# A two-tile start, a table load moved behind the first query copy, and a reordered middle in a one-core attention and deformable-convolution kernel

## The chip, the cores and the metric

One core of one Trainium2 chip. The metric is the device time of one execution in microseconds (us). In the text PE is TensorE (matrix products and transposes), DVE is VectorE, ACT is ScalarE, POOL is GpSimd, and SP only issues DMAs. Each of the five runs its own list of instructions in order, and they wait for each other by semaphores.

## What is computed

Two residual blocks on an image x of 64 x 64 pixels with 64 channels, all in fp32. Each normalises x over 32 groups of channels first (`_gn`). The first block is attention along one image axis with a gate:

```python
x = (msa - mu) * rsqrt(var + 1e-05) * ln_g + ln_b
q = (x @ Wq).reshape(B, N, L, N_HEAD, D_HID) * scaling
k = (x @ Wk).reshape(B, N, L, N_HEAD, D_HID)
v = (x @ Wv).reshape(B, N, L, N_HEAD, D_HID)
gate = jax.nn.sigmoid(x @ Wg + bg)
attn = softmax(einsum('bqihd,bkihd->bihqk', q, k), axis=-1)
out = einsum('bihqk,bkihd->bqihd', attn, v).reshape(B, N, L, HD)
return (gate * out) @ Wo + bo
```

The second block is a deformable 3 x 3 convolution: an ordinary convolution gives each pixel 27 numbers (two offsets and a mask for each of nine taps), the image is sampled bilinearly at the shifted taps, weighted by the mask, and multiplied by the kernel.

## The kernel before, in words

The 4096 pixels are cut into 32 tiles of 128. The program has a start, 33 steps of the first block, a middle, and 34 steps of the second block. The order on every engine is written out by hand, with one `body(t, u)` per engine and block; a step t works on tile t at its front and on tiles t-1 to t-5 behind it.

**The start.** The image is loaded, its group statistics are taken, and `ab` (scale and shift of each channel) comes out on VectorE. PE fills the time before that with warm-up products (`warm_up(WARM_FIRST[3])`, L1076). Then VectorE makes the normalised tiles `Y` by two passes (`y_here`, L720: times the scale, plus the shift), takes the layer norm's statistics of each tile (`measured`, L731, one BN_STATS a tile; `averaged`, L737, one BN_AGGR a tile), ScalarE takes the square root (`lroot`, L571), VectorE inverts it (L768) and writes the normalised tile `xh` (`normed`, L759). The root is taken by ScalarE for the first `PRE` = 4 tiles. Tiles 4 to 7 (`PRE2` = 8) have `Y` from VectorE as well, all later ones from GpSimd (`ys`, L422), and their roots come from Newton steps on GpSimd (`roots`, L400).

**A step of the first block.** PE transposes `xh` (L1129), VectorE writes it to `xT` (L810), PE multiplies it by the weights of queries, keys and gate (L1172, six products into banks 0 and 1). ScalarE copies queries and keys out (`qk`, L584) and takes Tanh of the gate (`tg`, L586). PE makes the scores S (L1143), waits for both `tg` and makes the values V (L1153), which land beside the gate in the same two banks; ScalarE copies them out (`vv`, L596). Only then may PE start the projection of the next tile. Beside that VectorE takes the largest score and subtracts it (L817, L820), ScalarE takes Exp (L605), and at the front of the next step but one PE transposes the result (`softmax_T`, L1099). So on PE, step by step, the order is: softmax_T(t-2), transpose of xh(t), S(t-1), V(t-1), products with the values, projection(t). ScalarE has to load Tanh's tables once before the first `tg`, and it does so by a one-element Tanh (`warm`, L573).

**The middle.** PE computes the offset convolution in two halves (`convolve`, L1240). Each half is copied out by ScalarE and VectorE (`offsets_T`, L657 and L937), transposed by PE (`offsets`, L1254) and copied again (`offsets`, L661 and L941). VectorE turns the offsets of a few tiles into hat weights (`weigh_lines`, L879, in groups listed in `HATS`) and one tile's hats into a sparse weight matrix `ws` (`windowed`, L918, which PE waits for); PE transposes that in nine turns (`tables_T`, L1261), ScalarE copies it out (`tables`, L639). A check that no offset reaches too far goes through VectorE and PE to the word `beyond` (L976), which all engines read before they branch into the second block's steps.

**A step of the second block.** PE: `tables_T(t)`, `samples(t-1)` (L1269, with a window of the image that SP has loaded into `win`), the convolution of tile t-2 (L1293). ScalarE copies tables and samples, VectorE prepares the next `ws` and adds the result (`finish`, L932). SP loads the window of tile j when the samples of tile j-4 are done, and stores results at the end.

Of the kernel before, what the change touches and what calls it, by code (L numbers as in the profile page):

```python
# [42 lines left out]
WARM_FIRST = (10, 0, 0, 21)  # L43
# [4 lines left out]
def build(nc, x, ln_g, ln_b, Wq, Wk, Wv, Wg, bg, Wo, bo, kern, bias, okern, obias, out):  # L48
    with ExitStack() as ctx:
# [174 lines left out]
        PRE, PRE2 = 4, 8  # L224
# [9 lines left out]
        HATS = [(0, 2), (2, 4)] + [(j, j + 4) for j in range(4, NT, 4)]  # L234
# [15 lines left out]
        def columns_of(ap, r, s_):  # L250

            return ap[:].rearrange("p (r q s i) f -> p r s i q f", r=2, q=4, s=2)[:, r, s_]

# [130 lines left out]
        def _(pool):  # L384
# [37 lines left out]
            def ys(first):  # L422

                shape = [P, CHUNK, C]
                at = slice(first, first + CHUNK)
                nc.gpsimd.tensor_tensor(Y[:, at], tiles(X, first, first + CHUNK), ab[:, 0, 0].unsqueeze(1).to_broadcast(shape), ALU.mult).then_inc(S["ytmp_ok"], 1)
                pool.wait_ge(S["ytmp_ok"], (first - PRE2) // CHUNK + 1)
                nc.gpsimd.tensor_tensor(Y[:, at], Y[:, at], ab[:, 1, 0].unsqueeze(1).to_broadcast(shape), ALU.add).then_inc(S["y_ok"], 1)
# [6 lines left out]
            pool.wait_ge(S["ab_ok"], 1)  # L435
            roots(0)
# [119 lines left out]
        def _(act):  # L556
# [13 lines left out]
            act.wait_ge(S["bn_ok"], 1)  # L570
            nc.scalar.activation(lroot[:, 0:PRE], mv[:, 0:PRE, 1], ACT.Sqrt, bias=eps[:, 0:1]).then_inc(S["lroot_ok"], 1)  # L571

            nc.scalar.activation(warm[:], eps[:], ACT.Tanh)  # L573
            act.wait_ge(S["w_in"], 16 * N_W)
# [4 lines left out]
            def body(t, u):  # L579
                if live(t, 1):  # L580
                    j, b = t - 1, (u - 1) % 2
                    act.wait_ge(S["proj_ok"], j + 1)
                    past(act, S["S_ok"], j - 1)
                    nc.scalar.activation(qk[:, b].rearrange("p i a t -> p i (a t)"), qk_ps, ACT.Copy).then_inc(S["qk_ok"], 1)  # L584
                    for a in (1, 0):
                        nc.scalar.activation(tg[:, j, a], bank[a][:, 2 * P:3 * P], ACT.Tanh, bias=bgh[:, a:a + 1], scale=0.5).then_inc(S["tg_ok"], 1)  # L586
# [58 lines left out]
            def body(t, u):  # L645
                if live(t, 0) and t > 2:
                    tables(t, u % 2)
                if live(t, 1):
                    j, b = t - 1, (u - 1) % 2
                    act.wait_ge(S["smp_ps"], j + 1)  # L650
                    past(act, S["z_ok"], j - 1)
                    for h in range(2):
                        i = nc.scalar.activation(smp[:, b, :, 32 * h:32 * h + 32], bank[3 + h][:, 0:KS * 32].rearrange("c (m n) -> c m n", n=32), ACT.Copy)  # L653
                    i.then_inc(S["smp_ok"], 1)
# [15 lines left out]
            offsets_T(1)  # L670
            tables(0, 0)
# [28 lines left out]
        def _(dve):  # L700
# [28 lines left out]
            y_here(0, PRE, 0)  # L729
# [14 lines left out]
            def seeds(n, step0, step1):  # L744
# [3 lines left out]
                for step in range(step0, step1):  # L748
                    if step == 0:
                        dve.wait_ge(S["bn_ok"], 2 if n == 0 else 2 + [last for first, last in STATS_AT.values()].index(r1) + 1)  # L750
# [14 lines left out]
            measured(0, 0, PRE)  # L765
            averaged(0, 0, PRE)
            dve.wait_ge(S["lroot_ok"], 1)
            nc.vector.reciprocal(rstd[:, 0:PRE], lroot[:, 0:PRE]).then_inc(S["lstd_ok"], 1)  # L768
            dve.wait_ge(S["lstd_ok"], 1)
# [25 lines left out]
            def body(t, u):  # L795
                if t < PRE:
                    normed(t, u % 2)
                if t == 1:
                    y_here(PRE, PRE2, 1)
                if t == 2:  # L800
                    averaged(1, PRE, PRE2)
                    seeds(0, 0, 3)
# [8 lines left out]
                if t == 1:  # L811
                    measured(1, PRE, PRE2)
# [12 lines left out]
                if t in STATS_AT:  # L825
                    first, last = STATS_AT[t]
                    dve.wait_ge(S["y_ok"], (last - 1 - PRE2) // CHUNK + 1)
                    measured(list(STATS_AT).index(t) + 2, first, last)
                    averaged(list(STATS_AT).index(t) + 2, first, last)
# [121 lines left out]
            offsets_T(1)  # L951
# [95 lines left out]
        def _(pe):  # L1047
# [221 lines left out]
            def samples(j, b, w):  # L1269
                pe.wait_ge(S["wsT_ok"], j * 3 + 3)  # L1270
                pe.wait_ge(s_win[w], windows_in(j, w))
                past(pe, S["smp_ok"], j)
                for s_ in range(SUB):
                    for g in range(2):
                        i = nc.tensor.matmul(  # L1275
                            bank[3 + s_ // 4][C * g:C * g + C, 0:KS * 32].rearrange("c (m n) -> c m n", n=32)[:, :, s_ % 4 * SH:s_ % 4 * SH + SH],
# [28 lines left out]
            convolve(1, (1, 2, 3, 5, 6, 7, 8)).then_inc(S["off_ps"], 1)  # L1305
            tables_T(0, 0)
            offsets(1)
# [63 lines left out]
```

## Time and profile before

| | us |
|---|---|
| median of 3 runs | 260.36 (259.97 to 260.48) |
| the profiled execution | 260.48 |
| its span in the trace | 258.7 |
| PE busy | 237.4 (92%) |
| DVE busy | 180.8 (70%) |
| ACT busy | 170.2 (66%) |
| POOL busy | 69.0 (27%) |

The profiled execution's own time holds 1.8 us outside its span. Times in rows are counted from the span's start. A row of the timeline gives the start, the duration, the engine, the source line and the operation with its tiles and shapes; behind it in brackets stands the idle time of the engine just before it and what ended that. A busy share is an average over stages with different limits, so the stage that a change touches has to be read by itself.

### The profile page before, as it was taken

To read this page: it belongs to the slowest core of one execution; us is meant where nothing else is said; L and a number is where in the kernel's file an instruction comes from. 1 tells how busy PE (TensorE), PEld (TensorE's weight loads), DVE (VectorE), ACT (ScalarE), POOL (GpSimd) and SP (SyncE) were. 2 spreads that over 40 slices of the span, in tenths; PEclk is the share of its full clock that TensorE was granted. 3 is DMA by queue.
4 is the path that set the end of the run, shared out by engine and by line. 5 is a ranking of instruction groups with operands and counts; after the bars stand their busy time and mean duration, and the time that the engine had idled before them with its cause. 6 is when DMAs were issued, how large, how long until landed. Compare 5 with 4: busy or idle time off the path is not lost.

```text
span 258.7 us, 13382 instructions
## 1 busy us (share of the span) xinstructions
PE 237.4 (92%) x5566; PEld 203.6 (79%) x5566; DVE 180.8 (70%) x643; ACT 170.2 (66%) x411; POOL 69.0 (27%) x231
## 2 busy tenths in 40 slices
PE   6798989999999999999998998789999999999974
PEld 6486777887878887888877776679999989898863
DVE  0477889888888887877776559767768495766510
ACT  1546768787778877877876616556676666666651
POOL 2004948700498407943324500000000000000000
PEclk9999999999999999999999999999999999999998
DMA  7730000001000020000100223222322232222334
GB/s 131 101 71 8 4 4 6 3 3 33 16 3 6 4 40 8 4 5 15 34 6 3 38 54 107 88 87 86 96 92 89 87 101 86 89 87 86 103 103 90
DMA packets 23991, 13.43 MB, mean 52 GB/s; under 512 B 19642, under 2 KB 19898, under 8 KB 23930
## 3 DMA queue, kind: packets, MB, share of 16 engines
q1 hardware_dynamic: 20618, 11.88, 17.5%
q10 hardware_dynamic: 3312, 0.69, 1.7%
q8 instruction: 45, 0.74, 1.2%
q14 instruction: 16, 0.13, 0.2%
HBM read 10.20 MB, written 2.34 MB: 48 GB/s over the span
## 4 chain that ended last, share of the span: by engine, by line
PE 70%; DVE 12%; DMA 7%; issue 5%; ACT 4%; SPq 0%; DVEq 0%; ACTq 0%
PE psum L1275 12%; PE psum L1266 11%; PE psum L1172 9%; PE psum L1143 6%; PE psum L1293 6%; PE psum L1099 5%; PE psum L1093 4%; DMA win<-padded 4%; PE psum L1153 4%; PE psum L1083 4%; ACT vv L596 3%; DMA X<-in_x 3%; DVE mx L817 2%; PE psum L1250 2%; PE psum L1051 2%
## 5 line engine op out<-in xcount | busy, mean ns | idle before, releaser
L643 ACT ACTIVATE wsT<-psum 128x512 f32<-128x512 f32 (+1 forms) x96 | 40.2, 492 | 17.1 <-PE psum L1266 17.0
L1275 PE MATMUL psum<-wsT,win 128*64 128x72 f32 x1024 | 39.1, 229 | 2.2 <-DMA win<-padded 1.1
L1266 PE MATMUL psum<-ident,ws 128*128 128x128 f32 x288 | 38.4, 279 | 2.9 <-DVE ws L916 2.3
L1275 PEld LDWEIGHTS psum<-wsT,win 128*64 128x64 f32 x1024 | 34.8, 137 | 7.9 <-issue 6.9
L913 DVE TENSOR_TENSOR ws<-tg 128x144 f32<-128x144 f32 (+2 forms) x192 | 37.4, 266 | 0.3 <-issue 0.2
L1266 PEld LDWEIGHTS psum<-ident,ws 128*128 128x128 f32 x288 | 30.9, 141 | 5.7 <-DVE ws L916 3.9
L653 ACT ACTIVATE smp<-psum 128x288 f32<-128x288 f32 x64 | 22.8, 408 | 17.7 <-PE psum L1275 15.7
L1172 PE MATMUL psum<-xT,wqkg 64*128 64x128 f32 x384 | 30.1, 287 | 3.9 <-ACT vv L596 3.6
L934 DVE TENSOR_TENSOR SQ<-psum,Y 128x64 f32<-128x64 f32 x32 | 7.2, 224 | 32.7 <-PE psum L1293 32.6
L1172 PEld LDWEIGHTS psum<-xT,wqkg 64*128 64x128 f32 x384 | 24.8, 187 | 6.6 <-issue 5.7
L605 ACT ACTIVATE pr<-pr 128x512 f32<-128x512 f32 x32 | 20.2, 630 | 12.7 <-DVE pr L820 12.7
L817 DVE TENSOR_REDUCE mx<-psum 128x8 f32<-128x512 f32 x32 | 22.1, 692 | 6.9 <-PE psum L1143 6.6
L1293 PE MATMUL psum<-kwd,smp 128*64 128x64 f32 x640 | 24.6, 222 | 0.9 <-issue 0.7
L1293 PEld LDWEIGHTS psum<-kwd,smp 128*64 128x64 f32 x640 | 21.9, 138 | 1.2 <-issue 0.9
L820 DVE TENSOR_TENSOR pr<-psum,mx 128x512 f32<-128x512 f32 x32 | 22.1, 692 | 1.1
L596 ACT ACTIVATE vv<-psum 128x256 f32<-128x256 f32 x32 | 12.3, 383 | 15.1 <-PE psum L1153 15.1
L1107 PE MATMUL psum<-vv,pT 64*64 64x33 f32 x1024 | 20.9, 218 | 0.5 <-issue 0.4
L1107 PEld LDWEIGHTS psum<-vv,pT 64*64 64x64 f32 x1024 | 20.0, 135 | 1.3 <-issue 0.9
L1099 PE MATMUL psum<-ident,pr 128*128 128x128 f32 x128 | 19.3, 274 | 0.8 <-ACT pr L605 0.8
L586 ACT ACTIVATE tg<-psum,bgh 128x128 f32<-128x128 f32 x64 | 19.8, 364 | 0.0
L584 ACT ACTIVATE qk<-psum 128x512 f32<-128x512 f32 x32 | 18.6, 581 | 1.3 <-PE psum L1172 1.3
L1143 PEld LDWEIGHTS psum<-qk 32*64 32x64 f32 x1024 | 12.5, 132 | 8.5 <-issue 8.2
(158 smaller groups left out, 393.3 us busy)
## 6 DMA issues: line engine op xcount, KB each, us to landing
win<-padded SPq DMA_DIRECT2D x32, 128.0 KB
win<-padded SPq DMA_DIRECT2D x32, 124.0 KB
out<-SQ SPq DMA_DIRECT2D x6, 128.0 KB, 5.3
padded<-X SPq DMA_DIRECT2D x42, 16.0 KB
X<-in_x SPq DMA_DIRECT2D x2, 256.0 KB, 5.8
X<-in_x ACTq DMA_DIRECT2D x2, 256.0 KB, 5.8
padded<-X SPq DMA_DIRECT2D x16, 14.0 KB
out<-SQ SPq DMA_DIRECT2D x2, 96.0 KB, 2.4
```

The costliest lines, as they stand in the source:

```text
L643: nc.scalar.activation(turned_at(b, a), bank[a][:, 0:len(TURNS[a]) * P].rearrange("s (m n) -> s m n", n=64), ACT.Copy).then_inc(S["wsT_ok" ...
L653: i = nc.scalar.activation(smp[:, b, :, 32 * h:32 * h + 32], bank[3 + h][:, 0:KS * 32].rearrange("c (m n) -> c m n", n=32), ACT.Copy)
L817: nc.vector.tensor_reduce(mx[:, b].rearrange("p (h a) -> p h a", h=4), sc, AX.X, ALU.max).then_inc(S["mx_ok"], 1)
L820: nc.vector.tensor_tensor(pr[:, b].rearrange("p (a h k) -> p h a k", a=2, k=64), sc, mx[:, b].rearrange("p (h a) -> p h a", h=4).unsqueeze ...
L913: i = nc.vector.tensor_tensor(to, across.unsqueeze(3).to_broadcast([P, 3, TX, n]), down[:, :, y0:y0 + n].unsqueeze(2).to_broadcast([P, 3, ...
L1099: i = nc.tensor.transpose(pT_ps[:, hp * P:hp * P + P], pr[:, j % 2, hp * P:hp * P + P], ident[:])
L1107: i = nc.tensor.matmul(o_ps[64 * lh:64 * lh + 64, h2, hp * VW:(hp + 1) * VW], pT[rows_, j % 2, hp * P + lh * 64:hp * P + lh * 64 + 64], vv ...
L1143: i = nc.tensor.matmul(s_ps[toks, h, a * 64:a * 64 + 64], qk[rows_, b, 0, a, toks], qk[rows_, b, 1, a, toks], start=True, stop=True, tile_ ...
L1172: i = nc.tensor.matmul(bank[r][:, a * P:a * P + P], wqkg[rows_, a], xT[rows_, u % 4], start=True, stop=True)
L1266: i = nc.tensor.transpose(bank[a][:, n * P:n * P + P], ws[:, b, k], ident[:])
L1275: i = nc.tensor.matmul(bank[3 + s_ // 4][C * g:C * g + C, 0:KS * 32].rearrange("c (m n) -> c m n", n=32)[:, :, s_ % 4 * SH:s_ % 4 * SH + S ...
L1293: i = nc.tensor.matmul(bank[6 + b][64 * h:64 * h + 64, 0:C], smp[:, b, at], kwd[:, k], start=(n == 0), stop=(n == LO - 1))
```

## The change

It has five parts, all of them in the start, the middle and the last step.

1. `HEAD` = 2 splits the first four tiles: `Y`, statistics, root and inverse are made for tiles 0 and 1 first, and for tiles 2 and 3 in steps 0 to 2. `Y` of tiles 4 to 7 moves from VectorE to GpSimd (`ys(PRE)`). Four warm-up products of 21 go.
2. ScalarE copies the first tile's queries and keys (`queries(0, 0)`) after the second root and ahead of the load of Tanh's tables. The wait for the weights' DMAs on ScalarE goes; PE waits for them ahead of the first transpose.
3. The second half's copy `offT` of the row r = 0 moves from VectorE to ScalarE, and on PE `offsets(1)` stands ahead of `tables_T(0, 0)`.
4. The hats of tiles 4 to 7 are made in two groups of two tiles.
5. The last tile's samples go to banks 0 and 1, without the wait for the copy of the samples before them.

```diff
-WARM_FIRST = (10, 0, 0, 21)
+WARM_FIRST = (10, 0, 0, 17)
...
-        PRE, PRE2 = 4, 8
+        HEAD, PRE, PRE2 = 2, 4, 8
...
-        HATS = [(0, 2), (2, 4)] + [(j, j + 4) for j in range(4, NT, 4)]
+        HATS = [(0, 2), (2, 4), (4, 6), (6, 8)] + [(j, j + 4) for j in range(8, NT, 4)]
...
+        def samples_at(j):
+            return 0 if j == NT - 1 else 3
...
             pool.wait_ge(S["ab_ok"], 1)
+            ys(PRE)
             roots(0)
...
-            act.wait_ge(S["bn_ok"], 1)
-            nc.scalar.activation(lroot[:, 0:PRE], mv[:, 0:PRE, 1], ACT.Sqrt, bias=eps[:, 0:1]).then_inc(S["lroot_ok"], 1)
+            def queries(j, b):
+                act.wait_ge(S["proj_ok"], j + 1)
+                past(act, S["S_ok"], j - 1)
+                nc.scalar.activation(qk[:, b].rearrange("p i a t -> p i (a t)"), qk_ps, ACT.Copy).then_inc(S["qk_ok"], 1)
+
+            for n, (first, last) in enumerate(((0, HEAD), (HEAD, PRE))):
+                act.wait_ge(S["bn_ok"], n + 1)
+                nc.scalar.activation(lroot[:, first:last], mv[:, first:last, 1], ACT.Sqrt, bias=eps[:, 0:1]).then_inc(S["lroot_ok"], 1)
+
+            queries(0, 0)
             nc.scalar.activation(warm[:], eps[:], ACT.Tanh)
-            act.wait_ge(S["w_in"], 16 * N_W)
...
-                        i = nc.scalar.activation(smp[:, b, :, 32 * h:32 * h + 32], bank[3 + h][:, 0:KS * 32].rearrange("c (m n) -> c m n", n=32), ACT.Copy)
+                        i = nc.scalar.activation(smp[:, b, :, 32 * h:32 * h + 32], bank[samples_at(j) + h][:, 0:KS * 32].rearrange("c (m n) -> c m n", n=32), ACT.Copy)
...
             offsets_T(1)
+            nc.scalar.activation(offT[:, 0, 1], bank[6][:, 0:256], ACT.Identity, bias=obc[:, 0:1]).then_inc(S["offT_d"], 1)
             tables(0, 0)
...
-            y_here(0, PRE, 0)
+            y_here(0, HEAD, 0)
...
-            measured(0, 0, PRE)
-            averaged(0, 0, PRE)
-            dve.wait_ge(S["lroot_ok"], 1)
-            nc.vector.reciprocal(rstd[:, 0:PRE], lroot[:, 0:PRE]).then_inc(S["lstd_ok"], 1)
-            dve.wait_ge(S["lstd_ok"], 1)
+            measured(0, 0, HEAD)
+            averaged(0, 0, HEAD)
+
+            def inverted(n, first, last):
+                dve.wait_ge(S["lroot_ok"], n + 1)
+                nc.vector.reciprocal(rstd[:, first:last], lroot[:, first:last]).then_inc(S["lstd_ok"], 1)
+                dve.wait_ge(S["lstd_ok"], n + 1)
+
+            inverted(0, 0, HEAD)
...
             def body(t, u):
+                if t == HEAD:
+                    inverted(1, HEAD, PRE)
                 if t < PRE:
                     normed(t, u % 2)
+                if t == 0:
+                    y_here(HEAD, PRE, 1)
                 if t == 1:
-                    y_here(PRE, PRE2, 1)
+                    measured(1, HEAD, PRE)
+                    averaged(1, HEAD, PRE)
...
                 if t == 1:
-                    measured(1, PRE, PRE2)
+                    dve.wait_ge(S["y_ok"], 1)
+                    measured(2, PRE, PRE2)
...
             windowed(0, 0)
-            offsets_T(1)
             windowed(1, 1)
...
                 pe.wait_ge(s_win[w], windows_in(j, w))
-                past(pe, S["smp_ok"], j)
+                if j < NT - 1:
+                    past(pe, S["smp_ok"], j)
...
             convolve(1, (1, 2, 3, 5, 6, 7, 8)).then_inc(S["off_ps"], 1)
+            offsets(1)
             tables_T(0, 0)
-            offsets(1)
             tables_T(1, 1)
```

Counts of semaphores that only follow from this (`bn_ok`, `y_ok`, `ytmp_ok`) are left out. Line numbers below are those of each program's own text.

ScalarE at the start, from the group root's `broot` to the first tile's values `vv`. Before:

```order
L568 ACTIVATE broot<-gvar 128x32
L571 ACTIVATE lroot<-mv,eps 128x4
L573 ACT_TABLE_LOAD
L573 ACTIVATE warm<-eps 128x1
L575 ACTIVATE bgh<-bgr 128x2
L584 ACTIVATE qk<-psum 128x512
L586 ACTIVATE tg<-psum,bgh 128x128 x2
L596 ACTIVATE vv<-psum 128x8x32
```

With the change:

```order
L574 ACTIVATE broot<-gvar 128x32
L583 ACTIVATE lroot<-mv,eps 128x2 x2
L579 ACTIVATE qk<-psum 128x512
L586 ACT_TABLE_LOAD
L586 ACTIVATE warm<-eps 128x1
L587 ACTIVATE bgh<-bgr 128x2
L597 ACTIVATE tg<-psum,bgh 128x128 x2
L607 ACTIVATE vv<-psum 128x8x32
```

The load, the one-element Tanh and the copy of the gate's bias stood ahead of the first `qk` and now stand between it and the first `tg`; the root is in two pieces ahead of `qk`.

VectorE from `ab` to the second `xT`. Before:

```order
L718 SCALAR_TENSOR_TENSOR ab<-gst,ab 128x64
L722 TENSOR_TENSOR Y<-X,ab 128x256
L726 TENSOR_TENSOR Y<-Y,ab 128x256
L734 BN_STATS bst<-Y 128x6 x4
L741 BN_AGGR mv<-bst 128x2 x4
L768 RECIPROCAL rstd<-lroot 128x4
L762 TENSOR_SCALAR xh<-Y,mv,rstd 128x128
L810 TENSOR_SCALAR xT<-psum,lng,lnb 128x128
L762 TENSOR_SCALAR xh<-Y,mv,rstd 128x128
L722 TENSOR_TENSOR Y<-X,ab 128x256
L726 TENSOR_TENSOR Y<-Y,ab 128x256
L810 TENSOR_SCALAR xT<-psum,lng,lnb 128x128
```

With the change, from `Y` on:

```order
L734 TENSOR_TENSOR Y<-X,ab 128x128
L738 TENSOR_TENSOR Y<-Y,ab 128x128
L746 BN_STATS bst<-Y 128x6 x2
L753 BN_AGGR mv<-bst 128x2 x2
L782 RECIPROCAL rstd<-lroot 128x2
L774 TENSOR_SCALAR xh<-Y,mv,rstd 128x128
L734 TENSOR_TENSOR Y<-X,ab 128x128
L738 TENSOR_TENSOR Y<-Y,ab 128x128
L831 TENSOR_SCALAR xT<-psum,lng,lnb 128x128
L774 TENSOR_SCALAR xh<-Y,mv,rstd 128x128
L746 BN_STATS bst<-Y 128x6 x2
L753 BN_AGGR mv<-bst 128x2 x2
```

Two passes of `Y` now stand between the first `xh` and the first `xT`, and the second tile's `xh` is followed by the statistics of tiles 2 and 3, which the second root waits for. On GpSimd two passes `Y<-X,ab` and `Y<-Y,ab` of 128x256 (L431, L433) come to stand at the very front, released by `ab`.

PE in the middle, from the second half of the offset convolution (`img,wofs`) on; `ident,ws` are the turns of `tables_T`, `wsT,win` the samples. Before:

```order
L1250 MATMUL psum<-img,wofs 32x256 x56
L1266 MATMUL psum<-ident,ws 128x128 x9
L1258 MATMUL psum<-ident,offT 128x128 x4
L1266 MATMUL psum<-ident,ws 128x128 x9
L1275 MATMUL psum<-wsT,win 64x9x8 x16
L1266 MATMUL psum<-ident,ws 128x128 x9
```

With the change:

```order
L1271 MATMUL psum<-img,wofs 32x256 x56
L1279 MATMUL psum<-ident,offT 128x128 x4
L1287 MATMUL psum<-ident,ws 128x128 x18
L1297 MATMUL psum<-wsT,win 64x9x8 x16
L1287 MATMUL psum<-ident,ws 128x128 x9
L1297 MATMUL psum<-wsT,win 64x9x8 x16
```

The four transposes of the second half's offsets moved ahead of the first tile's table turns, and wait there for both copies `offT`, which ScalarE now makes one behind the other.

## Rows read from the trace of the kernel before

**Rows 1.** Page, part 4: the chain that ended last, by engine

```profile
PE 70%; DVE 12%; DMA 7%; issue 5%; ACT 4%; SPq 0%; DVEq 0%; ACTq 0%
```

**Rows 2.** Timeline, ScalarE from the first root to the first gate: start, us, engine, line

```profile
15.24 0.30 ACT L571 ACTIVATE lroot<-mv,eps 128x4 f32<-128x4 f32 x1 [2.87 <-DVE mv L741]
15.56 1.28 ACT L573 ACT_TABLE_LOAD   x1
...
16.96 0.19 ACT L575 ACTIVATE bgh<-bgr 128x2 f32<-128x2 f32 x1
...
18.15 0.60 ACT L584 ACTIVATE qk<-psum 128x512 f32<-128x512 f32 x1 [1.00 <-PE psum L1172]
...
18.65 0.62 ACT L586 ACTIVATE tg<-psum,bgh 128x128 f32<-128x128 f32 x2
```

**Rows 3.** Timeline, PE: warm-ups, second projection, first softmax transposes

```profile
11.27 4.91 PE L1051 MATMUL psum<-ident,mean_of 128*128 128x128 f32 x42
...
20.36 0.94 PE L1172 MATMUL psum<-xT,wqkg 64*128 64x128 f32 x12
...
21.64 0.63 PE L1099 MATMUL psum<-ident,pr 128*128 128x128 f32 x4 [0.34 <-ACT pr L605]
```

**Rows 4.** Timeline, VectorE from the first tiles' `Y` to the first `xT`

```profile
13.14 0.42 DVE L722 TENSOR_TENSOR Y<-X,ab 128x256 f32<-128x256 f32 x1
...
14.12 0.61 DVE L734 BATCH_NORM_STATS2 bst<-Y 128x6 f32<-128x64 f32 x4
14.77 0.38 DVE L741 BATCH_NORM_AGGREGATE mv<-bst 128x2 f32<-128x6 f32 x4
...
15.79 0.35 DVE L762 TENSOR_SCALAR xh<-Y,mv,rstd 128x128 f32<-128x128 f32 x1
...
16.62 0.41 DVE L810 TENSOR_SCALAR xT<-psum,lng,lnb 128x128 f32<-128x128 f32 x1 [0.49 <-PE psum L1129]
```

**Rows 5.** Timeline, VectorE in a later step that takes statistics of two tiles

```profile
36.13 0.34 DVE L734 BATCH_NORM_STATS2 bst<-Y 128x6 f32<-128x64 f32 x2
...
36.51 0.25 DVE L741 BATCH_NORM_AGGREGATE mv<-bst 128x2 f32<-128x6 f32 x2
```

**Rows 6.** Groups by line, POOL: its pass of `Y` over four tiles (busy us, mean ns)

```profile
L426 POOL TENSOR_TENSOR Y<-X,ab 128x256 f32<-128x256 f32 x6 | 4.4, 726 | 0.0
```

**Rows 7.** Timeline, the end of the first block: POOL beside VectorE

```profile
143.88 0.32 POOL L507 TENSOR_TENSOR Y<-X,biasb 128x64 f32<-128x64 f32 x1
143.92 0.42 DVE L855 TENSOR_TENSOR x31g<-X 128x128 f32<-128x128 f32 x1
...
144.27 0.28 DVE L855 TENSOR_TENSOR x31g<-x31sq 128x128 f32<-128x128 f32 x1
```

**Rows 8.** Timeline, the middle: offset copies, transposes, table turns

```profile
155.80 0.47 ACT L659 ACTIVATE offT<-psum,obc 128x256 f32<-128x256 f32 x1 [2.76 <-PE psum L1250]
155.80 0.48 DVE L939 TENSOR_SCALAR offT<-psum,obc 128x256 f32<-128x256 f32 x1
...
155.84 1.20 PE L1266 MATMUL psum<-ident,ws 128*128 128x128 f32 x9
...
156.88 0.60 PE L1258 MATMUL psum<-ident,offT 128*128 128x128 f32 x4
...
160.88 1.20 PE L1266 MATMUL psum<-ident,ws 128*128 128x128 f32 x9 [0.62 <-DVE ws L916]
```

**Rows 9.** Timeline, hats of two tiles, of four, and the table turns behind them

```profile
152.72 0.56 DVE L890 TENSOR_TENSOR tg<-off,taps 128x108 f32<-128x108 f32 x2
...
165.05 0.90 DVE L890 TENSOR_TENSOR tg<-off,taps 128x216 f32<-128x216 f32 x2 [1.12 <-issue]
...
169.13 1.20 PE L1266 MATMUL psum<-ident,ws 128*128 128x128 f32 x9 [1.65 <-DVE ws L916]
...
172.00 1.20 PE L1266 MATMUL psum<-ident,ws 128*128 128x128 f32 x9
```

**Rows 10.** Timeline, PE: the last tile's samples

```profile
252.60 1.22 PE L1275 MATMUL psum<-wsT,win 128*64 128x72 f32 x32 [1.09 <-DMA win<-padded]
```

More of the change, by code:

```diff
@@ L426, in ys @@
                 nc.gpsimd.tensor_tensor(Y[:, at], tiles(X, first, first + CHUNK), ab[:, 0, 0].unsqueeze(1).to_broadcast(shape), ALU.mult).then_inc(S["ytmp_ok"], 1)
-                pool.wait_ge(S["ytmp_ok"], (first - PRE2) // CHUNK + 1)
+                pool.wait_ge(S["ytmp_ok"], (first - PRE) // CHUNK + 1)
                 nc.gpsimd.tensor_tensor(Y[:, at], Y[:, at], ab[:, 1, 0].unsqueeze(1).to_broadcast(shape), ALU.add).then_inc(S["y_ok"], 1)
@@ L581, in body @@
                     j, b = t - 1, (u - 1) % 2
-                    act.wait_ge(S["proj_ok"], j + 1)
-                    past(act, S["S_ok"], j - 1)
-                    nc.scalar.activation(qk[:, b].rearrange("p i a t -> p i (a t)"), qk_ps, ACT.Copy).then_inc(S["qk_ok"], 1)
+                    if j > 0:
+                        queries(j, b)
                     for a in (1, 0):
@@ L749, in seeds @@
                     if step == 0:
-                        dve.wait_ge(S["bn_ok"], 2 if n == 0 else 2 + [last for first, last in STATS_AT.values()].index(r1) + 1)
+                        dve.wait_ge(S["bn_ok"], 3 if n == 0 else 3 + [last for first, last in STATS_AT.values()].index(r1) + 1)
                         nc.vector.tensor_scalar(var, var, EPS, None, ALU.add).then_inc(S["seed"], 1)
@@ L795, in body @@
             def body(t, u):
+                if t == HEAD:
+                    inverted(1, HEAD, PRE)
                 if t < PRE:
                     normed(t, u % 2)
+                if t == 0:
+                    y_here(HEAD, PRE, 1)
                 if t == 1:
-                    y_here(PRE, PRE2, 1)
+                    measured(1, HEAD, PRE)
+                    averaged(1, HEAD, PRE)
                 if t == 2:
-                    averaged(1, PRE, PRE2)
+                    averaged(2, PRE, PRE2)
                     seeds(0, 0, 3)
@@ L826, in body @@
                     first, last = STATS_AT[t]
-                    dve.wait_ge(S["y_ok"], (last - 1 - PRE2) // CHUNK + 1)
-                    measured(list(STATS_AT).index(t) + 2, first, last)
-                    averaged(list(STATS_AT).index(t) + 2, first, last)
+                    dve.wait_ge(S["y_ok"], (last - 1 - PRE) // CHUNK + 1)
+                    measured(list(STATS_AT).index(t) + 3, first, last)
+                    averaged(list(STATS_AT).index(t) + 3, first, last)
                 if t in SEEDS_AT:
@@ L1275, in samples @@
                         i = nc.tensor.matmul(
-                            bank[3 + s_ // 4][C * g:C * g + C, 0:KS * 32].rearrange("c (m n) -> c m n", n=32)[:, :, s_ % 4 * SH:s_ % 4 * SH + SH],
+                            bank[samples_at(j) + s_ // 4][C * g:C * g + C, 0:KS * 32].rearrange("c (m n) -> c m n", n=32)[:, :, s_ % 4 * SH:s_ % 4 * SH + SH],
                             win[:, w, s_ * C:s_ * C + C],
```

## The prediction

> **What bounds the kernel now.** I read the page's chain of waits first: PE holds 70% of it, VectorE 12%, ScalarE 4% [rows 1]. So in most of the run an edit is worth something only if PE starts sooner. Then I read the timeline at the three places that the change touches, asking there which wait ends last.
>
> At the start the load of Tanh's tables lies free of charge: it runs from 15.56 to 16.84, the bias copy behind it ends at 17.15, and ScalarE then still waits 1.00 us for the first projection before `qk` at 18.15 [rows 2]. Behind `qk` two branches run side by side. One goes through the scores, VectorE and Exp to the first softmax transposes. The other goes through the gate (`tg`), the values V(0), their copy, and the second projection, since V(0) waits for both `tg` and projection(1) for the copy of V(0). On PE projection(1) stands ahead of the softmax transposes: it runs from 20.36 to 21.30, and PE then waits 0.34 us for Exp until 21.64 [rows 3]. So the reader should see that the gate's branch has only 0.34 us of slack.
>
> In the middle PE waits for VectorE's `ws`: 0.62 us ahead of the third tile's turns, 1.65 us ahead of the fifth's [rows 8, 9]. In the last step PE waits 1.09 us for the last window's DMA [rows 10].
>
> **Part 1, two tiles first.** Two passes of `Y` go from 256 columns to 128: 0.42 us each [rows 4] against 0.28 us for a pass of that width [rows 7], so 0.28 us for both. Statistics: 0.61 to 0.34; averages: 0.38 to 0.25 [rows 4, 5]. Together 0.68 us: `xh(0)` would end at 15.46 in place of 16.14. The 17 warm-ups take 17/21 of 4.91, so 3.97 us, and end at 15.25 [rows 3]; PE is ready, and dropping four costs nothing.
>
> Two things take from the 0.68. First, GpSimd's passes for tiles 4 to 7 (0.73 us each [rows 6]) now start with `ab`, beside VectorE's second pass of `Y`. Such a pair stands in the trace once: VectorE's 128-column pass over two operands in SBUF took 0.42 us beside a GpSimd pass of 0.32 us, and 0.28 us alone right after [rows 7]. That is 0.14 us for 0.32; scaled to 0.73 it is 0.32 us. The bounds are 0 and 0.62 (GpSimd holding VectorE off from 13.42, the end of its first pass, for a whole pass, with VectorE's second one due 0.11 later: between L722's end at 13.56 and the statistics at 14.12 lie 0.56 us, and 0.42 of that is a pass). I take 0.32, by the nearest row. Second, `Y` of tiles 2 and 3 now stands ahead of `xT(0)`: two passes of 0.28 and their gaps, 0.64 us, where VectorE waited 0.49 us for PE [rows 4], so 0.15 us. `xT(0)` comes at 16.62 - 0.68 + 0.32 + 0.15 = 16.41.
>
> **Part 2, `qk` ahead of the load.** `qk` now stands behind the second root. From the start of `xT(0)` that takes xT 0.41, xh(1) 0.35, two statistics 0.34, two averages 0.25 and the root 0.30 [rows 2, 4, 5], 1.65 us and with small gaps 1.73; `qk` used to follow `xT(0)` after 1.53 (16.62 to 18.15). So `qk` starts at 18.14, where it was, and the gain of part 1 is used up. It ends at 18.74. Now the load, the one-element Tanh and the bias copy stand behind it: 15.56 to 17.15, 1.59 us [rows 2], plus 0.07 for the semaphore. `tg` starts at 20.40 in place of 18.65, **1.75 us later**. V(0), its copy and projection(1) keep their distances, so projection(1) runs from 22.11 to 23.05. The softmax transposes stand behind it and start at 23.05 in place of 21.64: **+1.41 us** (1.75 less the 0.34 of slack). From there on the steps are a chain of the same instructions, so I carry the 1.41 through the first block. The bounds of the port put it between 1.09 and 1.71.
>
> A rule bears on the size of this. In the row the bias copy starts 0.12 us after the load's end, with the Tanh between them [rows 2], so the load costs its 1.28 us and no more. The Trainium skill (ScalarE: Activation LUTs, What ACT_TABLE_LOAD costs) adds a drain of about 1380 ns to every switch of table sets; by it the sum would be 1.38 us greater. The trace disagrees, and I go by the row.
>
> **Parts 3 and 4, the middle.** VectorE loses one `offT` of 0.48 us, but ScalarE makes it as a second copy behind its own, 0.47 us and some 0.4 of that not overlapped: ready near 156.65 in place of 156.28 [rows 8]. PE's four transposes wait for it, and the first tile's turns wait behind them: start at about 156.65 + 0.13 + 0.52 = 157.30 in place of 155.84, +1.46 us. ScalarE's table copies, the second tile's turns and the first samples follow that. Ahead of the third tile's turns PE had 0.62 us to spare [rows 8], so the lateness there is 0.84 us, and it reaches the check `beyond` and the branch through the samples that stand between.
>
> Behind the branch the hats of two tiles take less: from their first instruction to the turns behind them 152.72 to 155.84, 3.12 us, with `finish` 3.26; for four tiles 165.05 to 169.13, 4.08 us [rows 8, 9]. So the fifth tile's turns start at 165.05 + 0.84 + 3.26 = 169.15: +0.02. But now the next two tiles' hats lie ahead of the sixth tile's `ws`: VectorE, free 0.1 us before the turns, needs 3.26 us again, PE only 2.87 (169.13 to 172.00 [rows 9]). So the sixth tile's turns are late by 0.02 + 3.16 - 2.87, about **+0.3 us**. The bounds: -0.5 if the transposes cost PE nothing (0.82 less for the hats, 0.3 back), +0.6 if the two offT copies do not overlap and the gaps add up.
>
> **Part 5, the last samples.** Nothing: the last wait there is the window's DMA [rows 10], whose issue follows the samples of tile 27 and so moves with them. Some of the 1.09 us would come free only if the window came sooner.
>
> **The sum.** 1.41 + 0.3 + 0 = 1.7 us on the profiled execution's 260.48; the median of the three runs, 260.36, lies 0.12 below it. On the median that is 262.1 us. With the bounds of the port (1.09 to 1.71) and of the middle, taking its near half (-0.2 to +0.5), this case reaches from 261.2 to 262.6.
>
> **The rivals.**
> - *GpSimd shuts VectorE out for its whole pass.* Then part 1 gains only 0.06 and the sum is 0.3 us greater: 262.4. For it: VectorE did wait beside GpSimd [rows 7]; against: for less than half of GpSimd's pass there. The Trainium skill (SBUF — State Buffer, Who interferes with whom) says that an operation with two inputs in SBUF fully blocks behind a GpSimd instruction that reads SBUF. That two tiles first then gain nothing is also the way in which the change would not do what it says. Chance 0.2.
> - *Not slower: the gate's branch is not on the path.* If V(0) came less than 0.34 us late, the softmax transposes would still wait for Exp, and the scores' branch would set the time. Without the port's wait that one is 0.32 us earlier, with 0.3 lost in the middle: 260.3 us. For it: the chain of waits before does go through the scores. It decides at 0.34 us of lateness; against it stands the order, with 1.59 us between `qk` and `tg`. Chance 0.1.
> - *The middle gains.* The turns wait in PE's slack and the shorter hats count in full: -0.5 there, 261.3 us. Against: 1.46 us of lateness over 0.62 of slack. Chance 0.1.
> - *The last window comes sooner* than its samples need it, and the removed wait was the one that counted: up to 1.09 less, 261.0 us. Against: rows 10 name the DMA. Chance 0.05.
> - *TensorE's clock falls* while PE waits for `tg`. PE waited 1.65 us ahead of the fifth tile's turns, and these took 1.20 us as did the next [rows 9], so a wait of this size does not show it. About a projection's 0.94 us more, 263.0. Chance 0.03.
>
> **How the numbers follow.** The forecast has 0.52. Its own range is 261.2 to 262.6; to hold 8 in 10 I go down past the middle's and the last window's gain, short of the not-slower case, and a little up: 260.7 to 262.7. A measurement of this kernel can tell about 0.2%, 0.52 us, from no change. Faster by more than that (below 259.84) needs the second rival and the middle's or the window's gain with it: 0.06. Within it: 0.09, most of the second rival and a piece of the fourth. Slower: 0.85.
>
> **What would show it.** Right: on ScalarE the load stands behind the first `qk`, `tg` starts near 20.4, PE is idle ahead of V(0) for well over 1 us, projection(1) starts near 22.1 and the softmax transposes follow it without a wait for Exp. The second pass of `Y` on VectorE takes 0.4 to 0.9 us, not 0.28. The first tile's turns start some 1.5 us later against the end of the convolution, the sixth's about 0.3. The last samples still wait for the window. Wrong: `tg` within 0.4 us of 18.65; a second projection that does not set the softmax transposes; steps behind it that take the 1.4 us back; or a gap ahead of the last samples that has gone.

## The result, and the profile after

| kernel | median us | executions | ratio to the kernel before, 95% interval |
|---|---|---|---|
| before | 260.42 | 4 | |
| the change | 263.67 (262.08 to 264.35) | 4 | 1.0096 [1.0058, 1.0135] |

The change is slower, and its median lies 1.6 us above the forecast of 262.1 and 1.0 above the end of the range. The ratio is an estimate of its own, with its interval, and not the quotient of the two medians. The four executions differ in their mean granted TensorE clock: 262.08 us came with a clock of 1.000, the other three (263.53 to 264.35) with 0.990 to 0.992. The profiled one took 263.53 us, 261.8 of it the span, at 0.992.

Executions also differ in when the image and its statistics are ready, before anything that the change does on VectorE or ScalarE: in the fourteen profiles of this page VectorE's first pass of `Y` starts between 12.96 and 13.47 us. Where a few tenths matter below, places in the start are therefore counted from that pass; in the kernel before it stands at 13.14 [rows 4].

The timeline of the change's start on three engines (start in us, duration in us, engine, line, operation, and in brackets the idle time ahead and what ended it):

```profile
13.16 0.28 DVE L734 TENSOR_TENSOR Y<-X,ab 128x128 f32<-128x128 f32 x1
13.32 0.73 POOL L431 TENSOR_TENSOR Y<-X,ab 128x256 f32<-128x256 f32 x1 [10.97 <-DVE ab L730]
13.55 0.65 DVE L738 TENSOR_TENSOR Y<-Y,ab 128x128 f32<-128x128 f32 x1
...
16.41 0.41 DVE L831 TENSOR_SCALAR xT<-psum,lng,lnb 128x128 f32<-128x128 f32 x1
...
17.65 0.30 ACT L583 ACTIVATE lroot<-mv,eps 128x2 f32<-128x2 f32 x1 [2.39 <-DVE mv L753]
17.86 0.60 ACT L579 ACTIVATE qk<-psum 128x512 f32<-128x512 f32 x1
...
18.47 1.28 ACT L586 ACT_TABLE_LOAD   x1
...
19.88 0.19 ACT L587 ACTIVATE bgh<-bgr 128x2 f32<-128x2 f32 x1
20.09 0.63 ACT L597 ACTIVATE tg<-psum,bgh 128x128 f32<-128x128 f32 x2
20.77 0.45 PE L1174 MATMUL psum<-wv,xT 64*64 64x128 f32 x8 [1.78 <-ACT tg L597]
...
21.82 1.41 PE L1193 MATMUL psum<-xT,wqkg 64*128 64x128 f32 x12
23.16 1.11 PE L1120 MATMUL psum<-ident,pr 128*128 128x128 f32 x4
...
26.33 0.94 PE L1193 MATMUL psum<-xT,wqkg 64*128 64x128 f32 x12 [0.17 <-ACT vv L607]
27.48 0.63 PE L1120 MATMUL psum<-ident,pr 128*128 128x128 f32 x4 [0.21 <-ACT pr L616]
```

Read it from the load. It ran from 15.56 to 16.84 beneath an idle ScalarE [rows 2]; now it stands behind `qk`, from 18.47 to 19.75, and `tg` starts at 20.09 in place of 18.65. PE waits 1.78 us for it. So far the forecast's path is there. Then come two durations that it did not have: projection(1) takes 1.41 us and the softmax transposes 1.11, where before the same instructions took 0.94 and 0.63 [rows 3]. The busy times by stretch tell why (columns: PE, its weight loads, VectorE, ScalarE, GpSimd, then the granted clock as a share of 2.4 GHz, and DMA):

```profile
18.00:19.00 1.00, 1.00 (x37) 0.68 (x35) 0.89 (x5) 0.98 (x2) 0.00 (x0) 1.00 0.16 27
19.00:20.00 1.00, 0.00 (x0) 0.00 (x0) 0.89 (x3) 0.99 (x3) 0.00 (x0) 1.00 0.14 33
20.00:21.00 1.00, 0.23 (x8) 0.21 (x8) 0.96 (x5) 0.69 (x3) 0.00 (x0) 1.00 0.06 16
21.00:22.00 1.00, 1.00 (x14) 0.73 (x8) 0.79 (x7) 0.71 (x2) 0.03 (x1) 1.00 0.00 0
22.00:22.50 0.50, 0.50 (x8) 0.50 (x9) 0.00 (x0) 0.19 (x1) 0.37 (x2) 0.62 0.00 0
22.50:25.50 3.00, 3.00 (x53) 2.33 (x54) 0.65 (x2) 1.64 (x4) 2.14 (x11) 0.50 0.00 0
25.50:26.00 0.50, 0.50 (x40) 0.50 (x32) 0.47 (x2) 0.20 (x1) 0.41 (x3) 0.96 0.00 0
```

PE stood still from 19 to 20 and was busy 0.23 us of the next one. It was back at work when the clock fell: in the stretch from 22.50 to 25.50 it is 0.50, the lower of the two levels, 1.2 GHz. PE is then busy without a pause, because everything on it takes longer.

The middle and the last samples, timeline of the change:

```profile
158.12 0.47 ACT L670 ACTIVATE offT<-psum,obc 128x256 f32<-128x256 f32 x1 [2.77 <-PE psum L1271]
158.50 0.47 ACT L682 ACTIVATE offT<-psum,obc 128x256 f32<-128x256 f32 x1
...
159.01 0.66 PE L1279 MATMUL psum<-ident,offT 128*128 128x128 f32 x4 [1.00 <-ACT offT L682]
159.50 1.15 PE L1287 MATMUL psum<-ident,ws 128*128 128x128 f32 x9
...
166.70 0.14 DVE L997 TENSOR_SCALAR beyond<-far 1x1 int32<-1x1 f32 x1
...
171.09 1.20 PE L1287 MATMUL psum<-ident,ws 128*128 128x128 f32 x9 [0.70 <-DVE ws L938]
...
174.06 1.20 PE L1287 MATMUL psum<-ident,ws 128*128 128x128 f32 x9
...
255.23 1.22 PE L1297 MATMUL psum<-wsT,win 128*64 128x72 f32 x32 [1.15 <-DMA win<-padded]
```

The second offset copy of the convolution starts 2.32 us later than before (155.80 [rows 8]); that is what the start and the first block have cost, to some 0.6 us: of the programs that are the kernel before's up to here, two of the experiments below, hats_only and middle_tail, have this copy at 155.24 and 155.34 in their profiles, with the clock up. Against that copy the first turns are late by 1.34 us (159.50 - 158.12 against 155.84 - 155.80), but the sixth tile's turns are early by 0.26 (15.94 against 16.20 [rows 8, 9]). PE's wait ahead of the fifth tile's turns is down from 1.65 to 0.70. Yet the last samples are 0.31 us late against the copy (97.11 against 96.80), and they still wait for the window, 1.15 us [rows 10].

### The profile page after: what moved, and what is told of

Same layout as the page of the kernel before. It is cut to its first block, busy times and chain, and to the rows that moved or that the text cites. A ratio compares the mean times of both kernels' runs of the same rounds, so it can differ in the third digit from the quotient of the medians.

```text
span 261.8 us, 13377 instructions
## 1 busy us (share of the span) xinstructions
PE 237.0 (91%) x5558; PEld 203.0 (78%) x5558; DVE 181.1 (69%) x648; ACT 171.0 (65%) x413; POOL 70.5 (27%) x233
## 4 chain that ended last, share of the span: by engine, by line
PE 69%; DVE 10%; DMA 7%; ACT 6%; issue 5%; SPq 0%; DVEq 0%; ACTq 0%
PE psum L1297 13%; PE psum L1287 12%; PE psum L1193 9%; PE psum L1164 6%; PE psum L1315 6%; PE psum L1120 5%; PE psum L1114 4%; DMA win<-padded 4%; PE psum L1174 4%; PE psum L1104 4%; ACT vv L607 4%; PE psum L1271 3%; DMA X<-in_x 3%; DVE mx L839 2%; PE psum L1150 1%
## 5 line engine op out<-in xcount | busy, mean ns | idle before, releaser
L1128 PE MATMUL psum<-vv,pT 64*64 64x33 f32 x1024 | 20.0, 217 | 0.0
```

The source lines that it names most:

```text
L1128: i = nc.tensor.matmul(o_ps[64 * lh:64 * lh + 64, h2, hp * VW:(hp + 1) * VW], pT[rows_, j % 2, hp * P + lh * 64:hp * P + lh * 64 + 64], vv ...
```

## Experiments

The twelve runs together; the last column counts executions whose mean granted clock was 0.994 or less. The kernel before had 14 such of 76 in the same jobs.

| run | median us | ratio to before, interval | clock 0.994 or less |
|---|---|---|---|
| change_again | 263.34 | 1.0123 [1.0086, 1.0159] | 4 of 6 |
| fill | 261.97 | 1.0053 [1.0034, 1.0071] | 0 of 8 |
| load_late | 263.35 | 1.0126 [1.0087, 1.0165] | 5 of 6 |
| late_fill | 262.59 | 1.0076 [1.0055, 1.0097] | 0 of 6 |
| tanh_first | 264.27 | 1.0108 [1.0066, 1.0149] | 5 of 6 |
| pool_waits | 264.10 | 1.0117 [1.0086, 1.0149] | 4 of 6 |
| start_only | 263.43 | 1.0103 [1.0065, 1.0140] | 5 of 6 |
| middle_tail | 260.65 | 1.0011 [0.9992, 1.0030] | 2 of 12 |
| hats_only | 260.76 | 0.9998 [0.9971, 1.0025] | 2 of 12 |
| offsets_only | 260.94 | 1.0014 [0.9989, 1.0038] | 4 of 12 |
| newton | 261.31 | 1.0030 [1.0007, 1.0052] | 1 of 12 |
| newton_start | 261.24 | 1.0010 [0.9990, 1.0030] | 2 of 12 |

**Which part of the change.** start_only is the change with the middle and last samples of before, middle_tail the kernel before with those of the change:

```diff
-        HATS = [(0, 2), (2, 4), (4, 6), (6, 8)] + [(j, j + 4) for j in range(8, NT, 4)]
+        HATS = [(0, 2), (2, 4)] + [(j, j + 4) for j in range(4, NT, 4)]
...
```

> The changed kernel with the middle and the last step as before (hats of four tiles, the offset copy on VectorE, the old order on TensorE, the old banks). Theory: the loss is all in the start, so 0.3 above the changed kernel: 262.4 at a clock of 1.00, near 264 with a fallen clock. Rival (the middle loses too): below the changed kernel by 0.3 or more.

> The kernel before with the change's middle and last step alone (two-tile hats, the offset copy on ScalarE, the transposes first, the last samples in banks 0 and 1). Theory: 0.3 below the kernel before, near 260.1, clock 1.00, and the last samples still wait about 1.1 us for their window. Rival of the prediction (the middle loses 0.3): 260.7. Rival (the last samples' wait was the one that counted): 259.3 or less.

The loss is in the start: 263.43 us with it alone, 260.65 without it. The 0.3 us that either theory gave the middle cannot be told in these times.

**The clock.** fill is the change with seven products on a bank that nobody reads, where PE waits for the first gate:

```diff
+                if t == 1:
+                    warm_up(7, 7)
                 if live(t, 1):
                     j = t - 1
                     pe.wait_ge(S["tg_ok"], 2 * j + 2)
```

> The changed kernel with seven more warm-up products on TensorE between the first tile's scores and its values, where TensorE stood idle for 1.78 us. Theory (the load of Tanh's tables holds the values back, and TensorE's wait for it lets the granted clock fall): the granted clock stays at 1.00 in every run, the first softmax transposes come near 22.8 and the second ones near 26.3 in place of 27.48, and the time is 262.1, some 1.2 to 1.6 below the changed kernel. Rival (the clock falls for another reason, such as the four warm-ups that went, or falls by itself): the clock falls as before and the time stays near 263.7.

The first pass of `Y` and PE's rows in the timeline of fill:

```profile
13.28 0.28 DVE L734 TENSOR_TENSOR Y<-X,ab 128x128 f32<-128x128 f32 x1
...
19.05 1.83 PE L1072 MATMUL psum<-ident,mean_of 128*128 128x128 f32 x14
20.89 0.45 PE L1176 MATMUL psum<-wv,xT 64*64 64x128 f32 x8
...
21.94 0.94 PE L1195 MATMUL psum<-xT,wqkg 64*128 64x128 f32 x12
22.81 0.66 PE L1120 MATMUL psum<-ident,pr 128*128 128x128 f32 x4
...
25.17 0.94 PE L1195 MATMUL psum<-xT,wqkg 64*128 64x128 f32 x12
26.40 0.63 PE L1120 MATMUL psum<-ident,pr 128*128 128x128 f32 x4 [0.29 <-ACT pr L616]
```

The whole start of this execution is 0.12 us later than the change's, from the first pass of `Y` on (13.28 against 13.16); V(0) follows `tg` by 0.68 us in both, so the products do not hold it back. Still projection(2) comes at 25.17 in place of 26.33. The products add work and take time away: 261.97 us, with no execution under 0.997. All eight executions (261.56 to 262.41) lie below all of the change's that had 0.993 or less (262.81 to 264.46).

The other rival, the four warm-up products that went, is met by load_late below: it has all 21, and its clock was low in five of six executions. Together, the five kernels that keep PE waiting about 1.5 us or more here (the change, load_late, start_only, tanh_first, pool_waits) had a low mean clock in 26 of 34 executions, the two with the products in the gap in 0 of 14, the kernel before in 14 of 76. So the wait brings the fall, though not each time.

**The load by itself**, with everything else as before, then with the seven products:

```diff
+            queries(0, 0)
             nc.scalar.activation(warm[:], eps[:], ACT.Tanh)
-            act.wait_ge(S["w_in"], 16 * N_W)
             nc.scalar.activation(bgh[:], bgr[:], ACT.Copy, scale=0.5).then_inc(S["bghok"], 1)
...
-                    act.wait_ge(S["proj_ok"], j + 1)
...
+                    if j > 0:
+                        queries(j, b)
```

> The kernel before with one edit: Tanh's table load, the one-element Tanh and the bias copy stand behind the first copy of queries and keys. Theory: this alone makes the gate 1.7 us later (near 20.4) and the first softmax transposes 1.4 us later (near 23.0); with the clock at 1.00 the time is 261.8, with a fallen clock near 263. Rival (the two-tile start or GpSimd's passes cost the time): the load alone costs less than 0.4, 260.4 to 260.8.

> The kernel before with Tanh's load behind the first queries' copy, as in load_late, and the seven products on TensorE ahead of the wait for the gate, as in fill. Theory (the load costs about 1.2 us by itself and the fallen clock the rest): 261.5 to 261.9, the granted clock 0.997 or more in nearly every execution, first softmax transposes at 22.8 to 23.0. Rival (the seven products help the change in another way than by the clock, for example by covering its late second root): no better than load_late, 263 or more.

The timeline of load_late, whose profiled execution had a granted clock of 0.997 and took 261.54 us:

```profile
18.67 1.28 ACT L579 ACT_TABLE_LOAD   x1
...
20.29 0.63 ACT L590 ACTIVATE tg<-psum,bgh 128x128 f32<-128x128 f32 x2
...
20.97 0.45 PE L1157 MATMUL psum<-wv,xT 64*64 64x128 f32 x8 [1.77 <-ACT tg L590]
...
22.01 0.94 PE L1176 MATMUL psum<-xT,wqkg 64*128 64x128 f32 x12
```

The same wait, 1.77 us, here without a fall of the clock behind it: projection(1) takes 0.94 us. The other five executions of this kernel had a mean clock of 0.979 to 0.993 and took 262.97 to 266.21. late_fill kept the clock in all six executions, as expected, but at 262.59 it lies above the 261.5 to 261.9 I gave it: the load behind `qk` costs some 2.0 us by itself in the kernel before, and the change, with the same load, 1.4. The intervals of the two overlap. The traces give the early first tile 0.23 us of that: late_fill's projection(2) starts 12.12 us behind its first pass of `Y` (25.08 against 12.96), fill's 11.89.

**Two ways out that are none.** tanh_first puts the load ahead of `qk`, behind the second root; pool_waits holds GpSimd's passes until VectorE's first two are done:

```diff
-            queries(0, 0)
             nc.scalar.activation(warm[:], eps[:], ACT.Tanh)
+            queries(0, 0)
```

```diff
             pool.wait_ge(S["ab_ok"], 1)
+            pool.wait_ge(S["y0_ok"], 2)
             ys(PRE)
```

> The changed kernel with the table load ahead of the first copy of queries and keys, still behind the second root. Theory (what costs is that the load cannot start before the second root, whichever of the two stands first): load from 17.97, copy near 19.5, gate near 20.2, second projection near 21.9, so within 0.4 of the changed kernel. Rival (the copy's place ahead of the load is what costs): the gate comes 0.6 or more earlier and the time falls by as much.

> The changed kernel with GpSimd's passes of Y for tiles 4 to 7 held until VectorE has made Y of tiles 0 and 1. Theory: VectorE's second pass takes 0.28 in place of 0.65, the first copy of queries and keys comes about 0.2 to 0.37 earlier (it also waits for the projection and the second root), and so do the gate and all behind it: 0.2 to 0.4 below the changed kernel. Rival (the two engines don't share anything here, the pass was long for another reason): no change in the pass. Rival (GpSimd's passes are what costs): 1 us or more below.

The timeline of tanh_first, ScalarE and PE:

```profile
17.75 0.30 ACT L583 ACTIVATE lroot<-mv,eps 128x2 f32<-128x2 f32 x1 [2.39 <-DVE mv L753]
...
18.07 1.28 ACT L585 ACT_TABLE_LOAD   x1
...
19.47 0.58 ACT L579 ACTIVATE qk<-psum 128x512 f32<-128x512 f32 x1
...
20.10 0.49 PE L1164 MATMUL psum<-qk 32*64 32x64 f32 x32 [1.48 <-ACT qk L579]
```

Now the scores wait in place of the values. The copy's place against the load does not matter: `tg` starts 6.91 us behind the first pass of `Y` (20.17 against 13.26), in the change 6.93. With the load right behind the second root, at 17.75, nothing is won, so it is this root that puts the load on the path. And the timeline of pool_waits, VectorE's second pass:

```profile
13.19 0.28 DVE L735 TENSOR_TENSOR Y<-X,ab 128x128 f32<-128x128 f32 x1
13.59 0.29 DVE L739 TENSOR_TENSOR Y<-Y,ab 128x128 f32<-128x128 f32 x1
```

0.29 us in place of the change's 0.65. GpSimd's pass beside it costs 0.36 there, and `tg` comes 0.22 sooner behind the first pass (6.71 against 6.93), but the time does not show it: 262.29 and 262.61 in the two executions with the clock up, 264.08 to 264.42 in the others.

**The middle in pieces**: hats_only is the kernel before with the two-tile hats alone (the line of start_only's diff, the other way), offsets_only with the moved offset copy alone.

```diff
             offsets_T(1)
+            nc.scalar.activation(offT[:, 0, 1], bank[6][:, 0:256], ACT.Identity, bias=obc[:, 0:1]).then_inc(S["offT_d"], 1)
             tables(0, 0)
...
             windowed(0, 0)
-            offsets_T(1)
             windowed(1, 1)
...
+            offsets(1)
             tables_T(0, 0)
-            offsets(1)
             tables_T(1, 1)
```

> The kernel before with the hats of tiles 4 to 7 in two groups of two, nothing else. Theory (the order of the offset transposes is late by 0.6 at the branch, the shorter hats give back 0.95): the fifth tile's turns start 0.95 earlier (168.2 against 169.13), the sixth's are then held by the second group's hats and start 0.7 to 0.8 earlier; 259.6 us. Rival (the second group takes it all back): 260.3.

> The kernel before with the offset copy moved to ScalarE and the second half's transposes ahead of the first tile's table turns, nothing else. Theory: the word that all engines branch on comes 0.6 later, and the fifth tile's turns with it: 261.0 us. Rival (the middle gains by this part): 260.0 or less.

In time neither can be told from no change; the 259.6 that was expected of hats_only did not come. The traces tell more. From the convolution's second offset copy to the last samples, the five profiles with the old middle took 96.72 to 96.89 us, the seven with the whole new one 96.99 to 97.45, 0.42 more in the mean; hats_only took 97.01, offsets_only 96.94. The second offset copy and the samples in the timeline of hats_only:

```profile
155.24 0.47 ACT L659 ACTIVATE offT<-psum,obc 128x256 f32<-128x256 f32 x1 [2.76 <-PE psum L1250]
...
188.91 1.22 PE L1275 MATMUL psum<-wsT,win 128*64 128x72 f32 x32
192.20 1.22 PE L1275 MATMUL psum<-wsT,win 128*64 128x72 f32 x32 [0.36 <-ACT wsT L643]
195.12 1.22 PE L1275 MATMUL psum<-wsT,win 128*64 128x72 f32 x32
198.10 1.22 PE L1275 MATMUL psum<-wsT,win 128*64 128x72 f32 x32
...
252.25 1.22 PE L1275 MATMUL psum<-wsT,win 128*64 128x72 f32 x32 [1.10 <-DMA win<-padded]
```

The shorter hats do gain: against `beyond` the fifth tile's turns come 0.95 us sooner than before (4.39 against 5.34). But the steps of the samples, 2.87 us up to 188.91, take some 2.97 from 192.20 on; in the kernel before they change so only at 210.46. From `beyond` to the last samples it is 88.4 to 89.0 us in every profile, whatever the hats took. I read this as the pace of the window transfers, which the samples meet sooner; that is argued from these distances, no run takes the windows away.

In the profiled execution of offsets_only the clock fell at another place, in the convolution, where its program is that of before (busy times by stretch, columns as above):

```profile
145.00:146.00 1.00, 0.72 (x13) 0.50 (x12) 0.70 (x4) 0.78 (x4) 0.54 (x3) 1.00 0.23 42
146.00:147.00 1.00, 0.96 (x32) 0.60 (x32) 0.40 (x3) 0.98 (x3) 1.00 (x1) 0.61 0.23 40
147.00:149.00 2.00, 2.00 (x49) 1.24 (x41) 0.00 (x0) 0.73 (x2) 0.16 (x1) 0.50 0.25 47
```

So a mean clock of 0.99 does not tell the place, and a fall like this can come in the kernel before too.

**A version without the load on the path.** newton takes the second pair's roots by GpSimd's iteration, two steps, with VectorE's seeds, so that ScalarE needs Sqrt for the first pair only; newton_start has the old middle with it.

```diff
...
-        ROOTS = (PRE, PRE2), (PRE2, 16), (16, 24), (24, NT)
+        ROOTS = (HEAD, PRE), (PRE, PRE2), (PRE2, 16), (16, 24), (24, NT)
...
+            pool.wait_ge(S["y0_ok"], 2)
             ys(PRE)
             roots(0)
+            roots(1)
...
-            queries(0, 0)
             nc.scalar.activation(warm[:], eps[:], ACT.Tanh)
...
+            queries(0, 0)
...
                 if t == HEAD:
-                    inverted(1, HEAD, PRE)
+                    dve.wait_ge(S["std_ok"], 1)
...
```

> The change with the second pair's roots taken by GpSimd's iteration (two steps for that pair, seeds on VectorE right behind its averages) in place of ScalarE's Sqrt, so that Tanh's load goes right behind the first pair's root and the queries' copy behind the load; GpSimd's first pass waits for VectorE's two. Theory (the load's place is the whole loss; without it the early first tile is a gain): load at 15.0 and done before the first projection, queries' copy at 17.6, gate by 18.3, first softmax transposes at 21.2 to 21.5 (before 21.64), 260.0 to 260.4 and the granted clock as in the kernel before. Rival (the second pair's root is late by this way too, because GpSimd's steps end after 20.7): the third tile's normalization and projection(2) later than before by 0.3 or more, 260.6 to 261.2.

> As newton, with the middle and the last samples of the kernel before. Theory (the middle and the last samples are worth nothing either way): within 0.3 us of newton. Rival (the middle costs about 0.3): 0.3 or more under newton.

The timeline of newton:

```profile
13.01 0.28 DVE L736 TENSOR_TENSOR Y<-X,ab 128x128 f32<-128x128 f32 x1
...
14.78 1.28 ACT L586 ACT_TABLE_LOAD   x1
...
17.97 0.62 ACT L599 ACTIVATE tg<-psum,bgh 128x128 f32<-128x128 f32 x2
...
19.69 0.94 PE L1196 MATMUL psum<-xT,wqkg 64*128 64x128 f32 x12
...
20.96 0.63 PE L1123 MATMUL psum<-ident,pr 128*128 128x128 f32 x4 [0.34 <-ACT pr L618]
```

With the load back under the statistics the start is what the change was after: projection(1) at 19.69 against 20.36, the softmax transposes at 20.96 against 21.64, and the clock up in 11 of 12 executions. Counted from the first pass of `Y` (13.01 against 13.14) the lead is 0.54 us at projection(1), and in newton_start 0.53 (20.16 against 13.47). The time is not what was expected: 260.0 to 260.4, and 261.31 was measured. At the second offset copy newton stands at 155.40, which is no lead: the kernel before's own program has it anywhere from 155.24 to 155.80. The last samples stand at 252.66 against 252.60. Where the first block lets the lead go stays open. newton_start, 261.24, did not beat the kernel before either. None of the versions did.

**Do the change's times fall into two groups?**

> The change itself once more, in more executions, to see whether its time falls into two groups by the granted clock. Theory (one kernel, two times, by whether the clock falls behind the wait for the gate): executions with a mean granted clock of 0.997 or more at 261.6 to 262.6, those of 0.994 or less at 263.2 to 264.7, nothing between, and the second kind in most executions. Rival (the mean clock is only a sign of a longer run, not its cause): times spread evenly from 262 to 264.5, without a gap between the two kinds.

The ratio is 1.0123 [1.0086, 1.0159]. Six executions: 261.45 (clock 0.998), 263.0 (1.000), 262.81 (0.993), 263.67 (0.992), 264.46 (0.990), 264.2 (0.985). The gap that I expected is not there: 263.0 with the clock up, 262.81 with it down. Over all ten executions of the change the three with 0.998 or more have a median of 262.08, the seven with 0.993 or less 263.82, so 1.7 us between the medians. The executions of either kind scatter by some 1.6 us (261.45 to 263.00, 262.81 to 264.46), which the mean clock does not explain.

## Why the prediction was wrong

**Right: the path; its size was taken too large.** The forecast named the load behind `qk`, the wait for `tg`, and projection(1) ahead of the softmax transposes:

| | before | forecast | the change | fill |
|---|---|---|---|---|
| first pass of `Y` | 13.14 | | 13.16 | 13.28 |
| first `xT` | 16.62 | 16.41 | 16.41 | 16.52 |
| first `qk` | 18.15 | 18.14 | 17.86 | 17.98 |
| `tg` | 18.65 | 20.40 | 20.09 | 20.21 |
| projection(1) | 20.36 | 22.11 | 21.82 | 21.94 |
| softmax transposes | 21.64 | 23.05 | 23.16 | 22.81 |

With the clock held, fill, the transposes are late by 1.17 us where 1.41 was forecast with bounds of 1.09 and 1.71; 0.14 of that stands already at the first pass of `Y`, so the change's own part is 1.03. The term that was too large is `qk` behind `xT(0)`: 1.73 us was forecast, 1.45 measured. The forecast added recorded durations, and neighbouring records overlap (in the change xh(1) starts 0.32 us behind an `xT` that takes 0.41). `qk` starts 0.99 us behind projection(0) (17.86 against 16.87), as in load_late (18.05 against 17.07), where no second root stands ahead of it. So the gain of part 1 was not used up, and `tg` came 0.31 sooner than forecast. That fill's time, 261.97, is close to the 262.1 is in part luck: the kernel before took 260.63 beside it, so the rise is 1.34 us and not 1.7. It is what 1.03 in the start and the middle's 0.31 add up to.

The load costs its 1.28 us and no drain: the bias copy stands 0.13 us behind its end (19.75 to 19.88). The Trainium skill's figure for the drain (ScalarE: Activation LUTs, What ACT_TABLE_LOAD costs) is not borne out here by any of the profiles.

**Wrong: the clock.** The step that failed is the last rival. I gave it 0.03, on the argument that PE waited 1.65 us ahead of the fifth tile's turns without harm, "so a wait of this size does not show it". One wait at another place was no evidence against it. With this load and no products in the gap, four profiled executions had a low mean clock (the change twice, start_only, tanh_first), and in each the stretch at 0.50 lies behind this wait, between 21.5 and 25.6 us; the mean clock was low in 7 of 10 executions of the change. No fixed rule comes out of it: the same wait of 1.77 or 1.78 us went either way (the profiles of load_late and pool_waits at 1.00, the change's at 0.50). The Trainium skill (TensorE: Matmul & The Clock Gate, Part 1) says that the number of products which a kernel runs at the low clock at its start varies from run to run; no run here shows that, as the granted clock of the change's profile is 1.00 from the start to 22.00 us, but executions of one kernel do differ in the fall behind the wait. And the price was too small. I put "a projection's 0.94 us more" on it; counted from the first pass of `Y` it is 1.28 us by projection(2) (13.17 against fill's 11.89), 1.1 to 1.7 at the second offset copy (the four profiles with the fall 144.96 to 145.39 behind that pass, fill and pool_waits 143.89 and 143.72), and 1.7 between the medians above. As this case was the likelier one, the range ended 1.0 us under the median.

**The port.** Two tiles first does gain, and the second pass of `Y` is lengthened: 0.65 us, 0.37 over its 0.28, where 0.32 was the term. The size was nearly right, the scaling behind it not: I took the wait to grow with GpSimd's pass, 0.14 us for 0.32 [rows 7]. In both rows VectorE's pass ends about 0.15 us after GpSimd's does (144.34 after 144.20; 14.20 after 14.05). The Trainium skill (SBUF — State Buffer, Who interferes with whom) has VectorE blocked for the whole of GpSimd's instruction; that fits the rows better than a share of it, except that a full pass of 0.28 from GpSimd's end would end later than these did.

**The middle.** +0.3 was forecast, +0.31 stands in the profile and 0.42 over twelve profiles, but the steps were off: `beyond` is late by 0.59 (8.58 against 7.99), not 0.84, and the sixth tile's turns are early, not late. The loss does not lie in the turns. All seven profiles with the new middle have `beyond` late by 0.59, but so has offsets_only, whose last samples are only 0.12 later than the old middle's mean of 96.82; that the loss passes through `beyond` and the windows, and that the shorter hats' gain is given back on the way, is argued and not shown. **The last samples**: nothing, as forecast; the wait for the window is 1.15 us, before 1.09.

**Not slower** fell as argued: with `tg` 1.44 us late the gate's branch had no slack left.

## What to carry to other kernels

A wait that a change puts on TensorE can have two prices, its length and what a fallen clock adds behind it; when a trace shows neither a fall nor its absence at that place, the second price needs more than a small chance, and a run with products of no use in the gap settles it. A table load is free only as long as the last use of the old table comes early, so look for the late user and not at the place of the load. And a gain in one stage has to be looked for again behind the next: here neither the sooner turns nor the sooner first projections could be found at the end.

## What the runs showed of the hardware that was not expected

The clock fell when PE had been back at work for over 1 us: V(0) starts at 20.77, the clock is 1.00 up to 22.00 and 0.50 from 22.50. And seven products whose result nobody reads made a kernel 1.7 us faster by the medians (263.67 to 261.97; by the ratios to the kernel before, 1.0096 and 1.0123 against 1.0053, 1.1 to 1.8 us), and they end as the waited-for gate is ready, so that V(0) starts as long behind `tg` as without them, 0.68 us.
